# Loading register numbers four at a time in front of their use, instead of sixteen at a loop's turn

### What does this kernel compute?

```
edge_index = jnp.stack([src, dst])
x = _layernorm(x + _L0_gnn_ref(x, deg_isqrt[:, None], ..., src, dst, edge_type_500), axis=-1)
x = _layernorm(x + _L1_gnn_ref(x, edge_index, ...), axis=-1)
x = _layernorm(x + _L2_gnn_ref(x, L2_gnn_weight, src, dst), axis=-1)
x = _layernorm(x + _L3_gnn_ref(x, edge_index, ...), axis=-1)
# in each layer, for instance
agg = jax.ops.segment_sum(msg, edge_dst, num_segments=h.shape[0])
```

### Which lines change?

VectorE no longer loads a round's bases at its top. In front of an add whose base isn't there yet it loads up to four, for this add and the next three. ScalarE loads its bases ahead of every fourth group. What is left of the groups behind the loops is loaded on VectorE as before (6 numbers), on ScalarE as 4 and 1.

```
+LOADED = 4
...
                 def rounds(i, first):
                     n0 = 0 if first else -1
-                    base = bases(BG * i + n0, BG - 1 - n0)
                     done = n0
+                    base = {}
                     for q in range(BB):
                         make(BB * i + q + NH, q % NH)
                         while G * done + G - 1 <= T * q:
-                            add(BG * i + done, done % NSH, base[done - n0])
+                            if done not in base:
+                                few = min(LOADED, BG - 1 - done)
+                                base.update(zip(range(done, done + few), bases(BG * i + done, few)))
+                            add(BG * i + done, done % NSH, base[done])
                             done += 1
...
                 def evacuate(i, n):
-                    base = nc.values_load_multi_w_load_instructions(
-                        t.gbase[0:1, ds(BG * i, n)], engines=(mybir.EngineType.Activation,), min_val=0, max_val=N - 1,
-                        skip_runtime_bounds_check_because="minima of node numbers")[1]
                     for k in range(n):
+                        if k % LOADED == 0:
+                            base = nc.values_load_multi_w_load_instructions(
+                                t.gbase[0:1, ds(BG * i + k, min(LOADED, n - k))], engines=(mybir.EngineType.Activation,),
+                                min_val=0, max_val=N - 1,
+                                skip_runtime_bounds_check_because="minima of node numbers")[1]
                         act.wait_ge(mm_done, G * (BG * i + k) + G)
                         act.wait_ge(evac, BG * i + k + 1)
-                        nc.scalar.activation(m.counts[:, :, ds(base[k] + 1, WG - 1)], group_window(k % 4)[:, :, 1:WG],
+                        nc.scalar.activation(m.counts[:, :, ds(base[k % LOADED] + 1, WG - 1)], group_window(k % 4)[:, :, 1:WG],
                                              ACT.Copy).then_inc(evac, 1)
```

### What does the profiler show before the change?

One profiled execution on the slowest core, in us unless ns is written; L12 is line 12 of the kernel. 1 busy time (PEld: TensorE's weight loads), 2 busy tenths in 40 slices (PEclk: granted clock), 3 DMA queues, 4 the chain that ended last, 5 costly groups with the idle time before them and its releaser, 6 DMA issues. The chain is left out here.

```text
span 2575.4 us, 38881 instructions
## 1 busy us (share of the span) xinstructions
PE 2179.8 (85%) x12410; PEld 923.4 (36%) x12496; DVE 1996.3 (78%) x2714; ACT 1198.0 (47%) x1581; POOL 85.6 (3%) x145
## 2 busy tenths in 40 slices
PE   1898888889958888888888698888989889699998
PEld 1555555446622222222222222222222222145555
DVE  4887878523359999999999798988999999833223
ACT  0777777546722112211211287877878778400000
POOL 0000000011100000000000000000000000211000
PEclk9989999899979999999999898999999999899999
DMA  1000000046650000000000244443444444200000
GB/s 45 1 0 0 0 0 0 13 118 229 238 143 10 6 6 9 6 6 6 9 6 6 67 114 114 122 108 103 126 110 119 110 116 113 69 1 1 1 9 17
DMA packets 275243, 146.64 MB, mean 57 GB/s; under 512 B 178317, under 2 KB 270087, under 8 KB 275108
## 3 DMA queue, kind: packets, MB, share of 16 engines
q1 hardware_dynamic: 275139, 145.26, 20.2%
HBM read 105.16 MB, written 41.66 MB: 57 GB/s over the span
## 5 line engine op out<-in xcount | busy, mean ns | idle before, releaser
L1287 DVE CUSTOM_DVE_ANT_0 ps<-ps,max_mask 128x1536 f32<-128x1536 f32 (+1 forms) x400 | 700.4, 1819 | 14.6 <-PE ps L1241 14.6
L1540 DVE SCALAR_TENSOR_TENSOR counts<-counts,att_a 128x1792 f32<-128x1792 f32 x263 | 517.3, 2018 | 38.0 <-ACT counts L1520 38.0
L1520 ACT ACTIVATE counts<-ps 128x896 f32<-128x896 f32 x526 | 453.2, 915 | 181.8 <-PE ps L1464 180.4
L1464 PE MATMUL ps<-att_q,att_k 99*128 99x448 bf16 x1400 | 339.9, 366 | 48.3 <-issue 24.0
L1274 ACT ACTIVATE max_mask<-counts 128x3136 uint8 x24 | 67.6, 2816 | 528.6 <-DVE max_mall L1295 528.6
L467 ACT ACTIVATE counts<-ps 128x899 f32 x261 | 247.1, 947 | 99.0 <-PE ps L417 98.8
L1473 PE MATMUL ps<-counts,att_v 128*32 128x448 f32 x2104 | 261.7, 570 | 36.3 <-DVE counts L1540 8.1
L1464 PEld LDWEIGHTS ps<-att_q,att_k 99*128 99x128 bf16 x1400 | 110.5, 99 | 382.4 <-issue 172.2
L1241 PE MATMUL ps<-counts,max_q 96*128 96x512 bf16 (+1 forms) x700 | 170.0, 360 | 74.7 <-DVE max_mx L1287 52.2
L413 PE MATMUL ps<-hot 128*128 128x192 bf16 (+1 forms) x474 | 201.8, 442 | 32.2 <-DVE hot L319 32.2
L680 PE MATMUL ps<-counts 128*128 128x512 bf16 (+1 forms) x1036 | 206.0, 358 | 20.2 <-POOL counts L707 19.5
(11 more groups left out here) (207 smaller groups left out, 2413.4 us busy)
## 6 DMA issues: line engine op xcount, KB each, us to landing
att_k<-keys SPq DMA_DIRECT2D x175, 198.0 KB
att_v<-values SPq DMA_DIRECT2D x175, 128.0 KB
counts_turned<-counts SPq DMA_DIRECT2D x25, 784.0 KB, 4.9
att_a<-counts_turned SPq DMA_DIRECT2D x175, 112.0 KB
max_q<-queries SPq DMA_DIRECT2D x25, 192.0 KB, 3.0
att_q<-queries SPq DMA_DIRECT2D x7, 519.8 KB
queries<-fl_cuts SPq DMA_DIRECT2D x24, 128.0 KB
keys<-fl_cuts SPq DMA_DIRECT2D x24, 128.0 KB
```

Source lines behind the costliest of these rows:

```text
L1287: v.tensor_tensor_reduce(out=flat[:, lo:hi], in0=flat[:, lo:hi], in1=mask[slot][:, lo:hi], scale=1.0, scalar=0.0, op0=ALU.mult, op1=ALU.ma ...
L1464: last = nc.tensor.matmul(m.bank[2 * (n % NS) + z][:, 0:CW], k[i][:, 2 * h + z, :], q[:, 2 * h + z, :], start=True, stop=True)
L1520: nc.scalar.activation(e[n % NE][:, :, :], m.ps[:, 2 * (n % NS):2 * (n % NS) + 2, 0:CW], ACT.Exp).then_inc(exped, 1)
L1540: v.scalar_tensor_tensor(w, w, 1.0, a[i % DG][:, :].unsqueeze(1).to_broadcast([P, 4, CW]), op0=ALU.min, op1=ALU.mult).then_inc(weighed, 1)
```

### How fast was the old version?

| | us |
|---|---|
| median of 3 runs | 2577.5 (2577.25 to 2578.78) |
| the profiled execution | 2577.15 |
| its span, first to last instruction | 2575.4 |

### What was predicted before the run?

TensorE bounds the counting stage, stalled 34.7 us at 15 turns by VectorE's register load. Removing all of it, with nothing else late, gives 2577.15 - 34.7 = 2542.4, stated as 2542 us; 8-in-10 range 2537 to 2552.

### What happened to the run time?

New time over old: 0.9866, so faster.

The changed kernel takes 2543.28 us (median of 4 runs, 2542.22 to 2544.88) against 2577.68 for the kernel before on the same chip (4 runs, 2577.25 to 2578.78). The ratio is 0.9866, with a 95% interval from 0.9849 to 0.9884: 34.4 us less, where 35 had been forecast (2577 to 2542).

A forecast was written before the change was run, and what follows sets the result against it.

The forecast's parts named there:

- What bounds the stage: Counting stage: TensorE's beat of 1.479 us a group, plus 34.7 us of stall at 15 turns, all to be won.
- The load on VectorE's queue is the cause of the idle time: At each loop turn, VectorE's 4.08 us idle comes from its register load of 16 numbers, 3.61 us, not from TensorE.
- The turn without a load, 0.45 us: VectorE's loop turn: register add, branch and set-up alone cost some 0.45 us of engine time, not 4.1.
- A load of 4 in the loop, 1.0 us with ends at 0.55 and 1.41: VectorE's new short loads: each taken as 1.0 us, from lengths of other loads, since no row showed one.
- 0.9 us of cover, 0.1 us exposed: VectorE's loads behind three comparisons: the add is late only by load length less 0.9 us, so 0.1 us each.
- VectorE keeps up: Loop body: VectorE needs 22.0 us against TensorE's 23.66, so loads up to 1.41 us pass and TensorE stops waiting.
- The first rival: Counting loop: VectorE's loads of 4 exceed the 1.41 us slack; at 1.57 us, 10 us lost, 2552 us; chance 0.07.
- ScalarE at nothing: ScalarE's four loads of 4 per body, 0.56 us if fully exposed, cost nothing; its copy stays 1.5 us late at turns.
- The clock: TensorE's granted clock in the counting stage should stay at 1.00 without stalls, bringing next to nothing beyond the 34.7 us.
- The other stages: Outside the counting stage the change touches nothing; later stages only meet the clock in another phase.
- ScalarE becomes the wait: Counting loop turns: ScalarE's late copies make TensorE wait, say 0.5 us each, 8 us in all, 2550 us; chance 0.05.
- the load holds the engine up: VectorE's loads don't run beside its work: 2571 us at 1.0 us a load, 2596 at 1.41; chance 0.07, 0.05 slower.

The follow-up runs named there:

- e2: Kernel before with only ScalarE's loads split into fours, VectorE's load of 16 left at the turn: 2579.56 us, ratio 1.0001.
- e5: Changed kernel with each of VectorE's loads of 4 ahead of the step's comparisons instead of behind them: 2579.41 us, ratio 0.9999.
- e3: Kernel before, VectorE's load whole and at the turn, but 20 numbers from 16i - 4 instead of 16 from 16i - 1: 2545.55 us, ratio 0.9868.
- e7: Changed kernel with one load of one number ahead of every VectorE add: 2544.97 us, ratio 0.9868.
- e8: Changed kernel with VectorE's loads of 4 begun at multiples of 4, five a round: 2545.60 us, ratio 0.9870.
- e6: Changed kernel with VectorE's loads of up to 8 numbers, two a round: 2544.96 us, ratio 0.9869.
- e4: Kernel before with VectorE's load of 16 moved whole behind a round's first three comparisons, ScalarE unchanged: 2564.88 us, ratio 0.9943.
- e9: Changed kernel with ScalarE's loads begun one number earlier or later, off multiples of 4: 2545.80 us, ratio 0.9863.

### Why was the prediction right?

- **What bounds the stage.** 34.7 us of stall had been read from the beat of the groups, and 34.72 us went (417.78 - 383.06). e2 and e5 keep the stall, by two different routes.
- **The load on VectorE's queue is the cause of the idle time, not TensorE, which the row names.** Shown by e3: the load stays where it is in the code, and only how many numbers it takes and at which of them it begins is changed; the idle time falls from 4.08 to 1.83 us and the stall from 34.7 to 1.0.
- **The turn without a load, 0.45 us.** Found: 0.43 to 0.45 at 13 turns of the loop, and 0.76 at one, the first shown above.
- **A load of 4 in the loop, 1.0 us with ends at 0.55 and 1.41.** Found 0.965. Of two ways to draw the line, that from 6 to 16 numbers (0.97) was the right one; the other leaned on the load of one number at 0.55 us, which is not typical of one number (0.30 in e7). The time didn't hang on this choice: loads of 0.30 (e7), 0.34 (e8) and 1.85 us (e6) give it as well.
- **0.9 us of cover, 0.1 us exposed.** Found 0.16 ahead of the add at a turn and 0.27 with what shows behind it, about 0.06 ahead of the other three adds. This term was too low at the turn, which the slack took up. e4, with 2.72 us exposed of 3.61, shows the same 0.9, and e5 what becomes of it without the cover.
- **VectorE keeps up.** Yes, but the argument by the body's sum (2.05 us of slack, loads of up to 1.41 us) was only half of it. e4 shows the second limit, 1.77 us of idle time in one piece. The load of 16 would have passed neither, so the conclusion stood. The first rival's price, worked out from the sum alone, would have been off for a few long loads.
- **ScalarE at nothing.** Right as to the time, wrong in size and for the better: its load of 4 takes 0.31 us, not 0.56, as that of five numbers is one block and one number over. Its first copy behind a turn is 1.3 us late and not 1.5 (117.97 against a beat at 116.68, the start of the table load).
- **The clock.** It stays at 1.00 as foretold, and brings nothing beyond the stall: all of the 34.72 us is gone stall by the count of beats. That back-to-back matmuls at the low clock start twice as far apart, as the Trainium skill ("TensorE: Matmul & The Clock Gate", Part 1: The HAM clock gate) has it, is not seen for these operands: a group takes 1.50 us at 0.50 in the kernel before, and 1.48 from 70.71 to 72.19 us in e4, where the granted clock is 0.50 too. The changed kernel has no low stretch in this stage to look at.
- **The other stages** were let alone, and 0.7 us between the profiled executions is within what runs differ by.

Of the rivals, none came.

- That loads of 4 are longer than the slack: none of the 58 in the loop took more than 0.98 us. e6 shows that two of 1.85 us a body pass; four longer than 1.41 us were not run.
- That ScalarE becomes the wait: TensorE has no wait for ScalarE's copies in the stage, neither in the changed kernel nor in e9 with loads of 0.91 us.
- That the load holds the engine up: e5 makes this true, and the whole gain of 35 us is gone. By the prediction's own sum for this rival a load of 0.96 us would still have won 8 us (21.16 + 0.45 + 4 x 0.96 = 25.45 us a body). It was too low, as each load costs 0.1 to 0.2 us more than its own length.

### What carries over to other kernels?

When an engine stands idle at a loop's turn, look at what its own queue does there before believing the engine that the row names: a register load or branch isn't counted as busy and hides behind the next semaphore. Issue such a load behind work that is long enough to cover it, and begin it at a multiple of four numbers. Here either of the two alone was enough for nearly the whole gain: short loads behind the comparisons (the changed kernel), or one whole load left at the turn (e3). Moving the load of 16 without splitting it brought less than half (e4), and short loads on the wrong side of the work brought nothing (e5). When judging whether a wait is affordable, check it against both limits: the sum over the loop, and how far ahead the waiting engine can be when the wait comes, here by three buffers, a number that no run varied.

### What did the runs show of the hardware?

The length of a register load goes by where it begins. Places are counted from the start of `gbase`; where that row lies in memory was not varied. From places that are no multiple of four (16i - 1, 16i + 3, 255) 4, 6, 8 and 16 numbers took VectorE 0.965, 1.41, 1.845 and 3.61 us: 0.22 us for each number, on about 0.09 us. One number took 0.30 us from any place (e7). From multiples of four, 3, 4, 15 and 20 numbers took 0.75, 0.34, 1.57 and 1.35 us: about 0.25 us for each full block of four and 0.22 for each number over, on the same 0.09. 15 is then three blocks and three single numbers, 0.09 + 0.75 + 0.66 = 1.50, a little under what was found. In the first list the numbers are paid one by one even where blocks of four lie inside the range. Two loads of e6 in front of the loop fit within 0.05 us: 8 numbers from place 0 took 0.63 and 7 from place 8 took 1.05. ScalarE's fit within 0.07 us (4 numbers 0.31 or 0.91, 5 numbers 0.56, 16 numbers 1.02). What lies behind the blocks, whether the memory's port or the registers that are written, no run here tells apart; the destination registers weren't varied.

The Trainium skill ("Runtime: NRT & Kernel Launch", Instruction fetch mechanics) puts a load at about 200 ns a register even in bulk. It says so of the register loads that the runtime adds around a kernel; these here read a row of the kernel's own. The 0.22 us a number agree with it, for loads that begin off a multiple of four; for the others, at about 0.06 us a number in full blocks, it is some three times too high. The floor of about 600 ns that the Trainium skill ("DMA: Bandwidth & Descriptors", Latency and other measured facts) gives a load isn't there: one number took 0.30 us, 230 times over in e7.
